# Recurrent and semantic products in whole fp32, normalisation scaled in ScalarE, two elementwise steps moved from GpSimd to VectorE, and a new order of steps

### Which function is being tuned?

```python
h = relu(layernorm(x)); x = x + L0(h, adj)   # gates; relu(adj_in h * g0 + adj_out h * g1 + h * g2)
h = relu(layernorm(x)); x = x + L1(h, adj)   # sum over k of adj_k (h W_k), + bias   ("semantic stage")
h = relu(layernorm(x)); x = x + L2(h, adj)
h = relu(layernorm(x)); x = x + L3(h, adj)   # graph attention, softmax over masked scores

# L2: two graph convolutions, then LSTMs over windows of p = 1..4 nodes; each writes its last state into h
h = relu(adj @ (h @ Wg0 + bg0)); h = relu(adj @ (h @ Wg1 + bg1))
for p in range(1, 5):
    wins = h[:, :nw * p].reshape(B * nw, p, H)
    last = lstm_last(Wih[p-1], Whh[p-1], bih[p-1] + bhh[p-1], wins)   # p steps, each needs the state before
    h[:, arange(nw) * p + p - 1] = last
```

### Which lines change?

The recurrent products are made in fp32 from the hidden state and WhhT as they are: steps H and L of the inner time steps, the tiles WhhH and WhhL and the step rH are gone. The semantic adjacency product is made in fp32 from h1 and a_sem as they are: the steps h1H and h1L, semH and semL are gone. Norms 1 and 2 are no longer scaled by VectorE into a tile xn; ScalarE scales, shifts and rectifies each graph in one instruction, as it did for norms 0 and 3, with the factor nb from GpSimd. The steps e2 and s of GpSimd become one step e of VectorE. tc gets tiles of its own where it lay in WihT. The order of steps (PLAN) is new on every engine.

```diff
--- before.py
+++ after.py
@@ -57,10 +57,10 @@
             if p < MAX_SKIP or s % 2 == 0:
                 pe += [at + "xig", at + "xfo"]
             if s:
-                pe += [at + "rH", at + "rig", at + "rfo"]
+                pe += [at + "rig", at + "rfo"]
         act += [at + "i", at + "g"] + ([at + "f"] if s else []) + [at + "o", at + "tc"]
         dve += ([at + "ig", at + "fc"] if s else []) + [at + "c", at + "h"]
-        if not (last and p == MAX_SKIP):
+        if last and p < MAX_SKIP:
             dve += [at + "H", at + "L"]
     return dict(zip(("pe", "act", "dve"), (pe, act, dve)))
@@ -69,19 +69,18 @@
 WARM = {"warm0": 8, "warm1": 13}
 STEPS = {
     "const": {
-        "pe": ["warm1", "warm0", "colsum"],
-        "act": ["semH", "t0", "t1", "t2", "Wg0H", "W1H", "W2H", "U2H"],
-        "dve": ["warm", "half", "identb", "identr", "in0", "out0", "in1", "out1", "a_out", "a_in", "colsum", "ebH",
-                "maskb", "ebL", "W3H", "gb", "U4H", "gbO", "w2", "w2r", "w2b", "gbIF", "U3H", "w1", "W4H", "w1r"],
-        "pool": ["ones", "onesb", "zero", "ident", "sem0", "sem1", "dg", "semL", "r0", "r1", "Wg0L", "W2L", "U2L",
-                 "U4L", "W4L", "U3L", "W3L", "W1L"],
+        "pe": ["warm0", "colsum", "warm1"],
+        "act": ["t0", "t1", "t2", "Wg0H", "W1H", "W2H"],
+        "dve": ["identr", "warm", "half", "out0", "ebH", "identb", "colsum", "out1", "in0", "in1", "ebL", "a_in",
+                "a_out", "w2", "W3H", "w1", "maskb", "W4H", "gb", "gbIF", "gbO", "w1r", "w2r", "w2b"],
+        "pool": ["zero", "ident", "ones", "sem0", "dg", "onesb", "r0", "sem1", "r1", "W3L", "Wg0L", "W1L", "W2L",
+                 "W4L"],
     },
     "front": {
         "pe": ["hT", "gates", "in", "out", "z0", "z1", "z2", "z3", "sem"],
-        "act": ["h0", "hT", "tanh", "u1", "h1", "h1H", "z0", "z1", "z2", "z3", "h2"],
-        "dve": ["st0", "ag0", "ve0", "xn0", "gz", "g", "u", "x1", "st1", "ag1", "ve1", "xn1",
-                "x2", "st2", "ag2", "ve2", "xn2"],
-        "pool": ["rs0", "nb0", "e2", "s", "rs1", "nb1", "h1L", "rs2", "nb2"],
+        "act": ["h0", "hT", "tanh", "u1", "h1", "z0", "z1", "z2", "z3", "h2"],
+        "dve": ["st0", "ag0", "ve0", "gz", "g", "e", "u", "x1", "st1", "ag1", "ve1", "x2", "st2", "ag2", "ve2"],
+        "pool": ["rs0", "nb0", "rs1", "nb1", "rs2", "nb2"],
     },
     "gcn": {"pe": ["q", "w0", "w1", "w2"], "act": ["qH", "y0", "hin"], "dve": ["qL", "y1", "hinL"]},
@@ -89,16 +88,11 @@
     "att": {
         "pe": ["h", "hT01", "hT23", "wh01", "wh23", "z", "aT01", "aT23", "num01", "num23"],
         "act": ["h301", "h323", "hT01", "hT23", "wh01", "wh23", "p01", "p23", "aT01", "aT23"],
-        "dve": ["x3", "st3", "ag3", "ve3", "xn3", "ee", "lr", "n0", "nm", "r01", "out01", "r23", "out23"],
+        "dve": ["x3", "st3", "ag3", "ve3", "ee", "lr", "n0", "nm", "r01", "out01", "r23", "out23"],
         "pool": ["wh1", "rs3", "nb3"],
     },
 }
 
-ON_ACT = ("0", "3")
-for _tag in "0123":
-    _stage = "att" if _tag == "3" else "front"
-    _engine, _step = ("dve", "xn" + _tag) if _tag in ON_ACT else ("pool", "nb" + _tag)
-    STEPS[_stage][_engine].remove(_step)
 STAGES = tuple(STEPS)
 
...
         ig, fc = ([t[:, k * COLS // 2:(k + 1) * COLS // 2] for t in u2] for k in range(2))
         tf, hs = ([t[:, k * COLS // 2:(k + 1) * COLS // 2] for t in flat_of(e1)] for k in range(2))
-        y0, y1 = ([t.rearrange("p (b n) -> p b n", b=GB) for t in tiles] for tiles in (tg, tc))
-        hsH_pair, hsH = per_pair("hsH", [COLS // 2], F32R)
-        hsL_pair, hsL = per_pair("hsL", [COLS // 2], F32R)
+        y0, y1 = ([t[:, :].rearrange("p (b n) -> p b n", b=GB) for t in tiles] for tiles in (tg, tc))
         H = u1
         H2 = [t[:, :, :, :].rearrange("p k b d -> p (k b) d") for t in u1_pair]
 
...
@@ -511,18 +490,13 @@
                     pool.wait_ge(loaded["graph"], 16)
                     g.affine_select(out=a_sem[:, k, :], in_=adjT, compare_op=ALU.is_gt, fill=0.0, base=0,
                                     pattern=[[-sign, P]], channel_multiplier=sign).then_inc(done, 1)
-                if step == "semL":
-                    pool.wait_ge(*after_const("act", "semH"))
-                    g.tensor_tensor(a_semL[:, :, :], a_sem[:, :, :], a_semH[:, :, :], ALU.subtract
-                                    ).then_inc(done, 1)
                 if step == "Wg0L":
...
@@ -537,21 +511,6 @@
             def front(step, c, done):
                 if step[:2] in ("rs", "nb"):
                     norm_scale(step[:2], "front", c, step[2], done)
-                if step == "h1L":
-                    pool.wait_ge(*after("front", "act", c, step[:2] + "H"))
-                    g.tensor_tensor(hL[c][:, :, :], h[c][:, :, :], hH[c][:, :, :], ALU.subtract).then_inc(done, 1)
-
-                if step == "e2":
-                    pool.wait_ge(*after("front", "dve", c, "g"))
-                    g.tensor_tensor(e2[c][:, :, :], h[c][:, :, :], gg[c][:, :, 2:3].to_broadcast([P, GB, P]), ALU.mult
-                                    ).then_inc(done, 1)
-
-
-
-                if step == "s":
-                    pool.wait_ge(*after("front", "pool", c, "e2"))
-                    pool.wait_ge(*after("front", "act", c, "u1"))
...
@@ -647,27 +605,15 @@
                     ins.then_inc(done, 1)
                 if what == "ve":
                     dve.wait_ge(*after(stage, "dve", c, "ag" + tag))
-                    if tag in ON_ACT:
-                        v.tensor_scalar(ve[c][:, 1, :], mv[c][:, :, 0], -1.0, None, ALU.mult)
+                    v.tensor_scalar(ve[c][:, 1, :], mv[c][:, :, 0], -1.0, None, ALU.mult)
                     v.tensor_scalar(ve[c][:, 0, :], mv[c][:, :, 1], EPS, None, ALU.add).then_inc(done, 1)
-
-            def normed(stage, dst, src, c, tag, done):
-                dve.wait_ge(*after(stage, "pool", c, "rs" + tag))
-                for b in range(GB):
-                    ins = v.tensor_scalar(dst[c][:, b, :], src[c][:, b, :], mv[c][:, b, 0:1], rs[c][:, b:b + 1],
-                                          ALU.subtract, ALU.mult)
...
                     v.tensor_scalar(gg[c][:, :, :], gt[c][:, :, :], 0.5, 0.5, ALU.mult, ALU.add).then_inc(done, 1)
 
+                if step == "e":
+                    dve.wait_ge(*after("front", "dve", c, "g"))
+                    dve.wait_ge(*after("front", "act", c, "u1"))
+                    for b in range(GB):
+                        ins = v.scalar_tensor_tensor(out=u1[c][:, b, :], in0=h[c][:, b, :], scalar=gg[c][:, b, 2:3],
+                                                     in1=u1[c][:, b, :], op0=ALU.mult, op1=ALU.add)
+                    ins.then_inc(done, 1)
                 if step == "u":
-                    dve.wait_ge(*after("front", "pool", c, "s"))
...
@@ -729,17 +681,11 @@
                                            in1=ig_[:, 0:n], op0=ALU.mult, op1=ALU.add).then_inc(done, 1)
                 elif what == "H":
                     dve.wait_ge(*after(stage, "dve", c, at + "h"))
-                    if s < p - 1:
-                        v.tensor_copy(high[:, 0:n], h_[:, 0:n]).then_inc(done, 1)
-                    else:
-                        v.tensor_copy(phases_of(p + 1, c), by_phase(all_h, p + 1)).then_inc(done, 1)
+                    v.tensor_copy(phases_of(p + 1, c), by_phase(all_h, p + 1)).then_inc(done, 1)
                 elif what == "L":
                     dve.wait_ge(*after(stage, "dve", c, at + "H"))
-                    if s < p - 1:
-                        v.tensor_tensor(low[:, 0:n], h_[:, 0:n], high[:, 0:n], ALU.subtract).then_inc(done, 1)
-                    else:
-                        v.tensor_tensor(phases_of(p + 1, c, low=True), by_phase(all_h, p + 1), phases_of(p + 1, c),
-                                        ALU.subtract).then_inc(done, 1)
+                    v.tensor_tensor(phases_of(p + 1, c, low=True), by_phase(all_h, p + 1), phases_of(p + 1, c),
+                                    ALU.subtract).then_inc(done, 1)
...
-                        ins = a(dst[c][:, b, :], src[c][:, b, :], ACT.Relu, bias=nb[c][:, b:b + 1],
-                                scale=rs[c][:, b:b + 1])
-                    ins.then_inc(done, 1)
-                else:
-                    act.wait_ge(*after(stage, "dve", c, "xn" + tag))
-                    a(dst[c][:, graphs[0]:graphs[-1] + 1, :], xn[c][:, graphs[0]:graphs[-1] + 1, :], ACT.Relu
-                      ).then_inc(done, 1)
+                act.wait_ge(*after(stage, "pool", c, "nb" + tag))
+                for b in graphs:
+                    ins = a(dst[c][:, b, :], src[c][:, b, :], ACT.Relu, bias=nb[c][:, b:b + 1], scale=rs[c][:, b:b + 1])
+                ins.then_inc(done, 1)
 
             def front(step, c, done):
                 if step in ("h0", "h1", "h2"):
                     normed_relu(h, (xin, x1, x2)[int(step[1])], "front", c, step[1], done)
...
+                    pe.wait_ge(*after_const("pool", "dg", "sem0", "sem1"))
```

(159 more changed lines are left out.)

17 lines of the change are left out of this document (3 added, 14 removed), and 160 rows, old and new, of the table PLAN.

### What does the profiler show before the change?

The page is one execution under the profiler, slowest core; times in us unless marked ns, Lnnn a source line. Parts: engine busy times, 40 slices in busy tenths (PEclk is TensorE's granted clock), DMA queues, the critical chain, the costliest instruction groups (busy, mean ns, idle before and its releaser), DMA issues.

```text
span 177.1 us, 2759 instructions; the slowest of 8 cores (175.3 to 177.1 us)
## 1 busy us (share of the span) xinstructions
PE 151.6 (86%) x889; PEld 123.2 (70%) x889; DVE 138.5 (78%) x426; ACT 108.2 (61%) x263; POOL 47.6 (27%) x62
## 2 busy tenths in 40 slices
PE   6959968785999999999999997889777956399992
PEld 2346735473988988899979996759656845385681
DVE  3764699999898757669898978896886779477794
ACT  2196793636074638669787874654817380879990
POOL 2478786974967201000000000000000000513000
PEclk9996999999699999999999999999999995589999
DMA  4799300000000000000000000000000000000035
GB/s 94 173 192 272 120 0 0 6 0 0 2 6 0 0 0 0 4 0 0 4 0 0 0 0 4 2 2 0 0 4 0 0 0 0 0 0 0 4 88 151
DMA packets 7226, 4.98 MB, mean 28 GB/s; under 512 B 811, under 2 KB 6316, under 8 KB 7212
## 3 DMA queue, kind: packets, MB, share of 16 engines
q1 hardware_dynamic: 7212, 4.81, 10.6%
HBM read 3.76 MB, written 1.05 MB: 27 GB/s over the span
## 4 chain that ended last, share of the span: by engine, by line
PE 49%; DVE 28%; ACT 13%; issue 3%; POOL 3%; DMA 2%; SPq 0%; DVEq 0%; POOLq 0%
PE bank L1043 8%; ACT z L884 7%; PE bank L1051 7%; PE bank L1045 7%; PE bank L1010 6%; PE bank L998 3%; PE bank L948 3%; DVE st L641 3%; DVE hL L741 3%; DVE xn L657 3%; PE bank L986 2%; DVE xin L799 2%; DMA xin<-in_x 2%; PE bank L1018 2%; DVE u L751 2%
## 5 line engine op out<-in xcount | busy, mean ns | idle before, releaser
L884 ACT ACTIVATE z<-bank,gb 128x256 f32<-128x256 f32 (+2 forms) x78 | 37.3, 527 | 26.8 <-PE bank L1051 26.4
L532 POOL TENSOR_TENSOR rs<-ve,half 128x4 f32<-128x4 f32 x16 | 17.6, 1104 | 26.6 <-DVE ve L652 26.6
L559 POOL MEMSET wh<- 128x4 f32 x4 | 0.4, 105 | 77.4 <-DVE e L728 77.4
L1043 PE MATMUL bank<-hH,WihH 128*128 128x256 f32 (+1 forms) x56 | 18.9, 349 | 1.8 <-ACT z L884 1.6
L1043 PE MATMUL bank<-hsH,WhhH 128*128 128x256 f32 (+1 forms) x56 | 15.9, 308 | 3.8 <-DVE hsH L733 3.8
L657 DVE TENSOR_SCALAR xn<-x,mv,rs 128x128 f32<-128x128 f32 x32 | 17.8, 616 | 1.6 <-POOL rs L532 1.6
L1045 PE MATMUL bank<-hH,WihL 128*128 128x256 f32 (+1 forms) x56 | 18.1, 333 | 0.0
L1051 PE MATMUL bank<-hL,WihH 128*128 128x256 f32 (+1 forms) x56 | 15.7, 339 | 2.0 <-DVE hL L741 1.9
L1045 PE MATMUL bank<-hsH,WhhL 128*128 128x256 f32 (+1 forms) x56 | 15.4, 299 | 0.0
L1043 PEld LDWEIGHTS bank<-hsH,WhhH 128*128 128x128 f32 x56 | 11.0, 197 | 4.7 <-issue 4.7
L868 ACT ACTIVATE z<-bank 128x384 f32<-128x384 f32 x16 | 7.7, 490 | 10.1 <-PE bank L998 10.0
(11 more groups left out here) (150 smaller groups left out, 401.8 us busy)
## 6 DMA issues: line engine op xcount, KB each, us to landing
xin<-in_x SPq DMA_DIRECT2D x8, 128.0 KB, 5.1
WihT<-in_wih_t SPq DMA_DIRECT2D x1, 1024.0 KB, 10.9
out<-xin SPq DMA_DIRECT2D x8, 128.0 KB, 1.9
WhhT<-in_whh_t SPq DMA_DIRECT2D x1, 768.0 KB, 9.4
mats<-in_sem_gcn_w SPq DMA_DIRECT2D x1, 320.0 KB, 8.3
graph_t<-in_graph SPq DMA_DIRECT2D x1, 256.0 KB, 4.8
rows_bc<-in_rows SPq DMA_DIRECT2D x1, 192.0 KB, 6.1
attW<-in_att_w SPq DMA_DIRECT2D x1, 64.0 KB, 7.4
```

Source lines behind the costliest of these rows:

```text
L532: g.tensor_tensor(rs[c][:, :], ve[c][:, 0, :], half[:, :], ALU.pow).then_inc(done, 1)
L884: return a(dst, src, ACT.Tanh, bias=gb[:, p - 1, which:which + 1], scale=(1.0 if which == G else 0.5) * (1.0 if p == 1 else 0.5))
L1043: mm_(dst, high[:, which * P:(which + 1) * P], xH, start=which in opens, stop=False, skip_group_check=True)
```

### How long did it take before?

| what | before |
|---|---|
| time, median of 3 runs | 180.52 us (180.16 to 180.58) |
| profiled execution, its own time | 178.81 us |
| span of the slowest core in it | 177.1 us |
| PE / DVE / ACT / POOL busy | 151.6 / 138.5 / 108.2 / 47.6 us |
| DVE: scaling of norms 1 and 2 (L657, 32 of 128x128) | 17.8 us |
| DVE: high parts of the recurrent state (L733) | 2.9 + 1.3 us |
| DVE: low parts of the recurrent state (L739) | 4.2 + 2.0 us |
| DVE: scalar_tensor_tensor out of PSUM by graph (L685, 16 of 128x128) | 4.4 us |
| POOL: L542, L546, L554 (128x512, four each) | 5.1, 4.2, 5.1 us |
| ACT: norms 1 and 2 (L844, 8 of 128x512) | 5.0 us |
| ACT: norm 0 (L839, 16 of 128x128) | 6.5 us |

### What was expected?

The prediction took VectorE to bind in the front, VectorE and TensorE from 80 to 100 us, and step latency from 120 to 145. It summed 180.5 - 3.5 (front) - 1.5 (recurrence) to 175.5 us, range 170 to 181.5.

### What happened to the run time?

The edit saved 5.8% of the run time.

The kernel after takes 169.78 us (169.56 to 170.06, four runs) where the kernel before took 180.42 beside it; the ratio is 0.9416, with a 95% interval from 0.9394 to 0.9437.

A forecast was written before the change was run, and what follows sets the result against it.

The forecast's parts named there:

- the front: Front stages, 25 to 50 us: VectorE binds and loses about 12 us as scaling of norms leaves it; 3.5 us gained.
- the recurrence: Recurrent steps: 5 us won by lower latency, 3.5 lost to longer products on the path, net 1.5 us gained.
- The cap that the prediction set: Front, 25 to 50 us: TensorE can win back only its 6 idle us there, of which 3.5 were counted.
- The 1.0 us itself: Recurrence: each step's latency falls by 1.0 us, with five such steps behind each other in a pair.
- the step that the forecast read: Recurrence before: from the state's end at 134.46 to the first gate at 136.36 the chain took 1.90 us.
- The 3.5 us that were counted as lost on TensorE's path: Recurrence: longer fp32 products on the path take 3.5 us; with the adjacency product TensorE gets about 6 us more.
- Two readings behind these terms: Kernel before: VectorE and TensorE both full from 80 to 100 us; only recurrent steps, neither full, from 120 to 145.
- The attention stage: Attention stage: it keeps its work; no gain or loss was given for it.
- The way to the other side: TensorE, 151.6 us busy, ends last; latency was hidden, 6 us of longer products show: about 182.5 us; slower given 0.15.

The follow-up runs named there:

- e2: Not a run: a GpSimd step of the kernel before, which the change merged with another into one VectorE step; no time of its own.

### Why the prediction missed

**The main cause.** The gain is neither that of the operations nor that of the order, but of both together. Each engine runs its steps in a fixed list. In the table, "old order" is the lists of the kernel before with the new steps put in where the old ones stood, and "new order" is the lists of the kernel after, with the old steps, where they come back, put in right behind what they need:

| | old order | new order |
|---|---|---|
| old operations | 180.4 us | 197.1 us |
| new operations | 179.5 us | 169.8 us |

With the old order the new operations are not clearly faster than before (ratio 0.9961, 0.9918 to 1.0003); with the new order they are worth 27 us (197.1 to 169.8). With the old operations the new order costs 17 us. Those two figures hold for the one placement of the old steps that was run; a better one could make both smaller. That the new operations need the new order, 179.5 against 169.8 us, does not hang on it. With the new operations TensorE has 20.44 us of work from 25 to 50 us in the old order and 24.74 in the new one, both at a granted clock of 1.00, where the kernel before had 18.87.

**The step that failed.** The prediction summed two parts, 3.5 us from the front and 1.5 from the recurrence, and gave the new order of steps no term of its own: it stood at nothing, without a reason. It measured 9.7 us (179.5 to 169.8 with the same operations). In the old order the parts gave +1.2 us (norms 1 and 2 on ScalarE with the step e on VectorE, ratio 1.0065), -1.3 (adjacency product in fp32, 0.9929) and -3.5 (recurrent products in fp32, 0.9808), a sum of -3.6, and all of them together -0.7 (0.9961). In the new order, putting back the split recurrence alone costs 7.4 us and the old norms and steps e2 and s alone 12.5. No sum of prices taken from the trace before could give that, since that trace shows them in the other lists.

**The front, forecast 3.5 us** from less work on VectorE. Direction right, too small: the last semantic product began 5.2 us earlier (62.9 to 57.7), though the one ahead of it in the chain, the last product with a_out, began 1.3 us later (30.7 to 32.0). The cap that the prediction set, TensorE's 6 idle us from 25 to 50, was nearly used up: 5.9 us more of work lie there. Up to 1.6 of the 5.2 us come from a term that it did not have, the clock: the semantic product that took 4.47 us at a granted clock of 0.50 before takes 2.88 at 1.00. That does not explain the gain by itself, as with the new operations in the old order the clock stood at 1.00 there too and the last semantic product began at 63.9. The work that moved was priced well: scaling gone from VectorE, 17.8 us, the step e there instead, 5.8 us (5.4 forecast), and ScalarE's norms 1 and 2 from 5.0 to some 15.5 us (32 at 485 ns).

**The recurrence, forecast 1.5 us net**, 5 won as each of five steps gets 1.0 us shorter and 3.5 lost to longer products. The mis-sized term is what the lists give to the lower latency. From the last semantic product to the last recurrent one the kernel before took 87.3 us and the kernel after 80.8, 6.5 less; with the old order the same operations took 85.4, 1.9 less, near the forecast. The 1.0 us itself was too much. The first gate waits for two products, four instructions, which were counted as 0.86 us at their pace; from start to end they take 1.12 (136.90 to 138.02), and the step from the end of the state to the first gate 1.23 (136.84 to 138.07), where the step that the forecast read took 1.90. The new operations in the old order show the same, 1.22 us, with ScalarE idle for 1.83 us ahead of the gate, so it is the products that take it. But the last inner step of the kernel before was no such step. It took 3.64 us (146.59 to 150.23), as VectorE made another chain's norm statistics ahead of the high part and the granted clock was 0.50. The end of the state, the first product and the first gate of the last step, before and after:

```profile
146.26 0.33 DVE e L751
146.60 0.78 DVE st L641 x4
147.72 0.55 PE bank L1043
...
150.23 0.85 ACT z L884 x2
```

```profile
136.51 0.35 DVE e L697
136.90 1.99 PE bank L983 x8
```

```profile
138.07 0.84 ACT L814 ACTIVATE z<-bank,gb 128x256 f32<-128x256 f32 x2
```

So 2.4 of the 6.5 us lie in this one step. The prices of the products were right (0.43 us for 256 columns, 0.65 for an adjacency product against 0.64). The 3.5 us that were counted as lost on TensorE's path were covered, at least in large part, by its idle time, which fell from 25.5 to 13.1 us in the whole span while its busy time rose by 3.3. Two readings behind these terms were off too. From 120 to 145 us the kernel before does not run recurrent steps alone: LSTM input products start there until 139.9 us. And from 80 to 100 us TensorE was full, but VectorE had 18.07 of 20 us.

**Behind it.** The attention stage, which was said to keep its work, gave some time back: from the last recurrent product to the last attention product it took 23.3 us before and 25.7 after. This goes with the order: the stretch took 25.6 to 26.9 us in all five kernels with the new order behind the front, whatever their operations, and 23.0 to 24.1 in the six with the old one. A likely reason, not tested, is that the second pair of chains ends closer to the first now (last transposes of the state 5.5 us behind the first ones, before 10.2), so less of the first pair's attention is hidden behind the second's LSTM.

**The way to the other side** that the prediction named, TensorE as what really ends last, came true as a state but not as a loss: TensorE is busy for 92% of the span now, 86% before.

### What carries over to other kernels?

Where engines run fixed lists, a cheaper operation and the list made for it are one change. To judge the operation, make the list anew; to judge the list, run it with the operations it was made for: here each alone lay between 0.4% faster and 9% slower (the 9% for the one placement of the old steps that was run), and both together were 5.8% faster. A part that gives nothing alone (norms on ScalarE, 0.65% slower) can be the one that the whole needs most (12.5 us in the new order). For an estimate, look at what the bounding engine could win back: TensorE's 6 idle us from 25 to 50 us were nearer to the 5.2 us that the front gave than the 3.5 that were counted. And price a step of a chain by its instructions from start to end, not by their pace alone: two products at a pace of 0.43 us each took 1.12 us and not 0.86.

### What did the runs show of the hardware?

In the kernel before, VectorE's scaling of norms was slow because of GpSimd. The 32 instructions of 128x128 averaged 616 ns, with a median of 343 and a longest of 1421. Two runs took work from GpSimd and left the scaling as it was. The same four instructions of VectorE, and what GpSimd did beside them, in the kernel before:

```profile
37.99 4.03 DVE L657 TENSOR_SCALAR xn<-x,mv,rs 128x128 f32<-128x128 f32 x4
```

```profile
37.93 1.27 POOL L542 TENSOR_TENSOR hL<-h,hH 128x512 fp32r<-128x512 f32 x1
39.16 2.52 POOL L525 TENSOR_TENSOR WhhL<-WhhT,WhhH 128x512 fp32r<-128x512 f32 x2
```

With the adjacency product in fp32 alone, where the split hL is gone:

```profile
35.61 3.02 DVE L657 TENSOR_SCALAR xn<-x,mv,rs 128x128 f32<-128x128 f32 x4
```

```profile
35.55 2.49 POOL L525 TENSOR_TENSOR WhhL<-WhhT,WhhH 128x512 fp32r<-128x512 f32 x2
```

And with the recurrent products in fp32 alone, where the splits WhhL are gone:

```profile
40.95 2.06 DVE L657 TENSOR_SCALAR xn<-x,mv,rs 128x128 f32<-128x128 f32 x4
```

```profile
40.88 1.27 POOL L542 TENSOR_TENSOR hL<-h,hH 128x512 fp32r<-128x512 f32 x1
```

Beside three instructions of 128x512 on GpSimd the four took 4.03 us, beside two 3.02, beside one 2.06, and with GpSimd idle (at 59.60 us in the kernel before) 1.12: about 1 us for each. The Trainium skill, page "SBUF — State Buffer", section "Who interferes with whom", says that VectorE and GpSimd share a pair of ports which one instruction holds to its end, and names tensor_scalar among those that can take it. The trace agrees: the longest instruction, 1421 ns, is 1088 ns longer than the shortest, less than one GpSimd instruction of 1.27 us. Of the 17.8 us that left VectorE about 8.7 (an estimate: 32 at the mean of 616 less 32 at the median of 343 ns) were then waiting, not work.

The other thing is what one badly placed wait costs: with all new operations but the new order in the front alone, 3.55 us of idle TensorE from 60.7 us on were followed by a granted clock of 0.50 from 64 to 70 us, with products of 512 columns at 0.43 us in place of 0.23.
